# A graph network layer chain: the threshold mask made in the transposed layout, and the check of the entries moved into later stages

### What is the reference?

```python
feat_1 = x @ a[:Fdim]; feat_2 = x @ a[Fdim:]
e = leaky_relu(feat_1 + feat_2.T, 0.2)
att = where(adj > 0, e, NEG_INF)
U = softmax(att, axis=1)
prop_u = U @ x
rowsum = sum(U * 0.5 * U, axis=1)
...                                   # feat from prop_u, x and rowsum, then a soft threshold
pu = U @ feat
...                                   # layer 1 of the chain ends; x = layernorm(x + out)
x = layernorm(x + adj_norm @ (x @ W1) + b1)      # adj_norm from adj + eye
x = layernorm(x + mamba(layernorm(relu(adj @ x @ Wg + bg))))
x = layernorm(x + ...)                # last layer
```

### Which lines change?

The mask is no longer made in the row layout. `adj` alone is transposed; its copy is `mT`. The comparison of `feat_2 > -feat_1` is made in the transposed layout, where `feat_2` is a scalar of the partition (`nf2`) and `feat_1` runs along the free axis (`f1g`, 512 columns for four tiles, broadcast from memory): eight `tensor_scalar` instructions of 128x512 a tile, fp32 in and fp8 out, one group of four tiles ahead (`over`, two buffers). `s1T` is then `mT AND over`, on 32-bit words. The second set of transposes and its four copies on ScalarE are gone. The count of odd entries leaves stage one: it sweeps half of the columns in stage two and a quarter each in stages three and four, for which `adj` is read from memory a second time, and the flag is settled after stage four instead of after stage one. In stage one TensorE now runs its product with `s2T` as one block of 32 after that with `s1T`, and the first low halves of `y1` and `y2` are made all `y1` first. VectorE's loop is unrolled by eight tiles instead of two, and SyncE's is written out.

```diff
@@ -172,12 +172,22 @@
+        over = [s1r[:, :, :].rearrange("p a n -> p (a n)").bitcast(F8).rearrange("p (b i) -> p b i", i=BANK),
+                f2row[:, 0:N].bitcast(F8).rearrange("p (b i) -> p b i", i=BANK)]
+        overw = [o.rearrange("p b i -> p (b i)").bitcast(I32).rearrange("p (b w) -> p b w", w=P) for o in over]
+        f1g = y2b[:, NT - 8:NT, :].rearrange("p t d -> p (t d)").bitcast(F32).rearrange("p (g i) -> p g i", i=BANK)
+        NG = NT // 4
+        CHECK = {"b": (0, N // 2), "c": (N // 2, 3 * N // 4), "d": (3 * N // 4, N)}
         cwrow = s1r[:, 0, 0:2 * DI * KC].bitcast(F32)
         PS = ctx.enter_context(nc.psum_tensor("PS", [P, 8, BANK], F32))
         stS = nc.dram_tensor("scratch_s1T", [NT, P, N], U8).ap()
         stM = nc.dram_tensor("scratch_mT", [NT, P, N], U8).ap()
+        f1d = nc.dram_tensor("scratch_f1", [1, N], F32).ap()
...
@@ -866,29 +877,43 @@
-            q.dma_start(f2d, f2row[0:1, 0:N]).then_inc(S["s_f2d"], 16)
-            def step(it, par, static):
-                if static is None or static < NT - 2:
-                    q.wait_ge(S["a_adjE"], 4 * (it + 1))
-                    q.wait_ge(S["a_s1"], it + 1)
-                    passed(q)
-                    q.dma_start(adjt[:, par, :], adj_rows[bass.ds(it + 2, 1)].rearrange("o p n -> (o p) n")).then_inc(S[f"adj{par}"], 16)
-                q.wait_ge(S["a_s1E"], 4 * (it + 1))
-                passed(q)
-                q.dma_start(stS[bass.ds(it, 1)].rearrange("o p n -> (o p) n"), s1T[:, par, :].bitcast(U8)).then_inc(S[f"a_stS{par}"], 16)
-                q.dma_start(stM[bass.ds(it, 1)].rearrange("o p n -> (o p) n"), mT[:, par, :].bitcast(U8)).then_inc(S[f"a_stM{par}"], 16)
-            step(0, 0, 0)
-            step(1, 1, 1)
-            with q.Fori(1, NT // 2 - 1) as i:
-                step(i * 2, 0, None)
-                step(i * 2 + 1, 1, None)
-            step(NT - 2, 0, NT - 2)
-            step(NT - 1, 1, NT - 1)
+            q.dma_start(f1d, f2row[0:1, 0:N]).then_inc(S["s_f1d"], 16)
+            q.dma_start(f2d, f2row[1:2, 0:N]).then_inc(S["s_f2d"], 16)
+            def group(g):
+                q.dma_start(f1g[:, g % 2, :], f1d[0, g * BANK:(g + 1) * BANK].partition_broadcast(P)).then_inc(S[f"f1_{g % 2}"], 16)
+            q.wait_ge(S["s_f1d"], 16)
+            group(0)
+            group(1)
+            for it in range(NT):
+                par = it % 2
+                if it + 2 < NT:
+                    q.wait_ge(S["a_adjT"], 4 * (it + 1))
+                    q.dma_start(adjt[:, par, :], adj_rows[it + 2]).then_inc(S[f"adj{par}"], 16)
+                if it % 4 == 0 and it // 4 + 2 < NG:
+                    q.wait_ge(S["a_c"], it + 4)
+                    group(it // 4 + 2)
+                q.wait_ge(S["a_adjE"], 4 * (it + 1))
+                q.dma_start(stM[it], mT[:, par, :].bitcast(U8)).then_inc(S[f"a_stM{par}"], 16)
+                q.wait_ge(S["a_s1"], it + 1)
+                q.dma_start(stS[it], s1T[:, par, :].bitcast(U8)).then_inc(S[f"a_stS{par}"], 16)
             for par in range(2):
                 q.wait_ge(S[f"a_stS{par}"], 16 * NT // 2)
                 q.wait_ge(S[f"a_stM{par}"], 16 * NT // 2)
+            def entries(st, it, par, static):
+                if static is None or static >= 2:
+                    q.wait_ge(S[st + "_chk"], it - 1)
+                elif st == "b":
+                    q.wait_ge(S["a_adjT"], 4 * NT)
+                else:
+                    q.wait_ge(S["b_chk" if st == "c" else "c_chk"], NT)
+                passed(q)
+                lo, hi = CHECK[st]
+                q.dma_start(adjt[:, par, 0:hi - lo], adj_rows[bass.ds(it, 1), :, lo:hi].rearrange("o p n -> (o p) n")).then_inc(S[f"{st}_adj{par}"], 16)
...
@@ -907,6 +932,7 @@
+                entries("b", it, par, static)
...
@@ -918,6 +944,7 @@
+                    entries(st, it, par, static)
...
@@ -956,43 +982,39 @@
+                def turned(g):
+                    if not new:
+                        return
+                    if static != 0:
+                        p.wait_ge(S["a_adjE"], 4 * it + (g - 3))
+                    bank = PS[:, 4 + g, :].bitcast(BF16)
+                    for k in range(8):
+                        j = 8 * g + k
+                        ins = p.transpose(bank[:, k * P:(k + 1) * P], tops[:, par, j * P:(j + 1) * P], idb[:])
+                    ins.then_inc(S["a_adjT"], 1)
+                turned(0)
+                turned(1)
                 for g in range(4):
-                    if new:
-                        if static != 0 or g >= 2:
-                            p.wait_ge(S["a_adjE"], 4 * it + g - 1)
-                        bank = PS[:, 4 + g % 2, :].bitcast(BF16)
-                        for k in range(8):
-                            j = 8 * g + k
-                            ins = p.transpose(bank[:, k * P:(k + 1) * P], tops[:, par, j * P:(j + 1) * P], idb[:])
-                        ins.then_inc(S["a_adjT"], 1)
                     if old:
                         if static == 1:
                             p.wait_ge(S["s_y0"], 8 * g + 8)
                         if g == 0:
-                            p.wait_ge(S["a_s1E"], 4 * it)
+                            p.wait_ge(S["a_s1"], it)
                             if static is None or static >= 3:
                                 p.wait_ge(S["a_tail"], it - 2)
                             passed(p)
                         for j in range(8 * g, 8 * g + 8):
                             p.matmul(PS[:, 2 * op, 0:2 * COLS], s1T[:, op, j * P:(j + 1) * P], y1[:, j, :], start=(j == 0), stop=(j == NT - 1))
-                if new:
-                    p.wait_ge(S["a_s1"], it + 1)
-                for g in range(4):
-                    if new:
-                        if static != 0 or g >= 2:
-                            p.wait_ge(S["a_s1E"], 4 * it + g - 1)
-                        bank = PS[:, 6 + g % 2, :].bitcast(BF16)
-                        for k in range(8):
-                            j = 8 * g + k
-                            ins = p.transpose(bank[:, k * P:(k + 1) * P], s1r[:, par, j * P:(j + 1) * P], idb[:])
-                        ins.then_inc(S["a_s1Tp"], 1)
-                    if old:
-                        if g == 0:
-                            p.wait_ge(S["a_s2"], it)
-                            passed(p)
-                        for j in range(8 * g, 8 * g + 8):
-                            ins = p.matmul(PS[:, 2 * op + 1, 0:2 * COLS], s2T[:, op, j * P:(j + 1) * P], y2[:, j, :], start=(j == 0), stop=(j == NT - 1))
+                    if g < 2:
+                        turned(g + 2)
                 if old:
+                    p.wait_ge(S["a_s2"], it)
+                    passed(p)
+                    for j in range(NT):
+                        if static == 1 and j % 8 == 0:
+                            p.wait_ge(S["s_y0"], NT + j + 8)
+                        ins = p.matmul(PS[:, 2 * op + 1, 0:2 * COLS], s2T[:, op, j * P:(j + 1) * P], y2[:, j, :], start=(j == 0), stop=(j == NT - 1))
...
@@ -1091,7 +1112,7 @@
-                s.activation(f2row[:, b * BANK:(b + 1) * BANK], PS[:, b, :], ACT.Copy).then_inc(S["s_fc"], 1)
+                s.activation(f2row[0:2, b * BANK:(b + 1) * BANK], PS[0:2, b, :], ACT.Copy).then_inc(S["s_fc"], 1)
...
@@ -1110,9 +1131,9 @@
-                for t in range(NT):
-                    s.activation(y1[:, t, 0:D], xs[:, t, :], ACT.Copy, scale=Es[:, 0, t:t + 1])
-                    s.activation(y2[:, t, 0:D], xs[:, t, :], ACT.Copy, scale=Es[:, 1, t:t + 1]).then_inc(S["s_init"], 1)
+                for k, y in ((0, y1), (1, y2)):
+                    for t in range(NT):
+                        s.activation(y[:, t, 0:D], xs[:, t, :], ACT.Copy, scale=Es[:, k, t:t + 1]).then_inc(S["s_init"], 1)
...
@@ -1131,15 +1152,7 @@
-                        s.activation(mT[:, par, g * 1024:(g + 1) * 1024], PS[:, 4 + g % 2, :].bitcast(BF16), ACT.Copy, saturate=False).then_inc(S["a_adjE"], 1)
-                if static is None or static < NT:
-                    for g in range(4):
-                        s.wait_ge(S["a_s1Tp"], 4 * it + g + 1)
-                        if g == 0 and (static is None or static >= 2):
-                            s.wait_ge(S[f"a_stS{par}"], (it - par) * 8)
-                            s.wait_ge(S["a_prod"], it - 1)
-                        passed(s)
-                        s.activation(s1T[:, par, g * 1024:(g + 1) * 1024], PS[:, 6 + g % 2, :].bitcast(BF16), ACT.Copy, saturate=False).then_inc(S["a_s1E"], 1)
+                        s.activation(mT[:, par, g * 1024:(g + 1) * 1024], PS[:, 4 + g, :].bitcast(BF16), ACT.Copy, saturate=False).then_inc(S["a_adjE"], 1)
...
@@ -1274,46 +1286,60 @@
-                for t in range(NT):
-                    v.wait_ge(S["s_init"], t + 1)
-                    v.scalar_tensor_tensor(out=y1[:, t, COLS:COLS + D], in0=xs[:, t, :], scalar=Es[:, 0, t:t + 1], in1=y1[:, t, 0:D], op0=ALU.mult, op1=ALU.subtract)
```

(112 more changed lines are left out.)

### What did one profiled run look like?

The page is one execution under the profiler, slowest core; times in us unless marked ns, Lnnn a source line. Parts: engine busy times, 40 slices in busy tenths (PEclk is TensorE's granted clock), DMA queues, the critical chain, the costliest instruction groups (busy, mean ns, idle before and its releaser), DMA issues.

```text
span 1676.4 us, 29749 instructions
## 1 busy us (share of the span) xinstructions
PE 1335.5 (80%) x9426; PEld 955.3 (57%) x9426; DVE 1273.8 (76%) x2058; ACT 723.9 (43%) x1079; POOL 347.4 (21%) x202
## 2 busy tenths in 40 slices
PE   6288988888888999997998997789477766956454
PEld 5177777777776999996887776533133232313122
DVE  3799999999995666664554323699987996898795
ACT  3666756666662111111222255436434723652321
POOL 0000000000000000000000000165645663564562
PEclk8589999999998999998998999889878978987898
DMA  5156655555543434432332222577647864774772
GB/s 181 75 209 233 236 225 225 225 225 225 225 175 131 158 143 152 158 135 101 123 122 94 113 90 98 179 259 255 242 150 262 284 222 167 257 267 164 266 275 88
DMA packets 82397, 310.76 MB, mean 185 GB/s; under 512 B 10521, under 2 KB 19489, under 8 KB 78241
## 3 DMA queue, kind: packets, MB, share of 16 engines
q1 hardware_dynamic: 82338, 310.11, 51.4%
HBM read 273.88 MB, written 36.19 MB: 185 GB/s over the span
## 4 chain that ended last, share of the span: by engine, by line
PE 40%; DVE 24%; issue 23%; ACT 5%; POOL 3%; DMA 2%; DVEq 2%; SPq 0%; ACTq 0%; POOLq 0%
PE PS L1049 9%; PE PS L1012 7%; PE PS L1016 7%; DVE mT L519 4%; DVE y L525 4%; PE PS L994 3%; POOL s2T L487 3%; PE PS L373 3%; DVE s2T L1316 2%; PE PS L332 2%; ACT PS L443 1%; PE PS L381 1%; PE PS L987 1%; DVE s1r L1296 1%; PE PS L1032 1%
## 5 line engine op out<-in xcount | busy, mean ns | idle before, releaser
L373 PE MATMUL PS<-mT,idf 128*128 128x512 f32 x512 | 286.2, 697 | 165.4 <-DVE mT L519 165.4
L487 POOL TENSOR_TENSOR s2T<-feat,adjt 128x1024 f32<-128x1024 f32 x128 | 321.0, 2508 | 420.1 <-DMA adjt<-scratch_bc 212.4
L525 DVE TENSOR_TENSOR_SCAN y<-PS,state,s2T 128x1024 f32<-128x1024 f32 x128 | 299.1, 2338 | 40.8 <-POOL s2T L487 20.8
L373 PEld LDWEIGHTS PS<-mT,idf 128*128 128x128 f32 x512 | 102.1, 215 | 345.4 <-DVE mT L519 250.3
L443 ACT ACTIVATE PS<-y2b,Aneg 128x1024 f32 (+1 forms) x128 | 142.1, 1116 | 249.9 <-DVE y L525 224.8
L1049 PE MATMUL PS<-y,mT 128*128 128x256 f16 x2048 | 244.8, 281 | 4.1 <-DVE y L1445 2.0
L1049 PEld LDWEIGHTS PS<-y,mT 128*128 128x128 fp8e4 x2048 | 204.3, 101 | 35.3 <-issue 5.6
L519 DVE TENSOR_TENSOR mT<-y,adjt 128x1024 f32<-128x1024 f32 x128 | 177.2, 1385 | 19.5 <-PE PS L373 19.5
L1142 ACT ACTIVATE s1T<-PS 128x1024 fp8e4<-128x1024 bf16 x128 | 130.7, 1023 | 134.7 <-PE PS L987 134.7
L994 PE MATMUL PS<-y,s2T 128*128 128x262 f16 x1024 | 151.3, 295 | 8.8 <-DVE s2T L1316 8.7
L1296 DVE SCALAR_TENSOR_TENSOR s1r<-adjt 128x4096 bf16<-128x4096 f32 x32 | 141.6, 4424 | 9.1 <-DVE deg L1334 5.1
(11 more groups left out here) (201 smaller groups left out, 1526.8 us busy)
## 6 DMA issues: line engine op xcount, KB each, us to landing
adjt<-scratch_bc SPq DMA_DIRECT2D x256, 512.0 KB, 4.5
adjt<-in_adj_dram SPq DMA_DIRECT2D x32, 2048.0 KB, 7.7
mT<-scratch_mT SPq DMA_DIRECT2D x96, 512.0 KB, 3.2
scratch_s1T<-s1T SPq DMA_DIRECT2D x32, 512.0 KB, 2.7
scratch_mT<-mT SPq DMA_DIRECT2D x32, 512.0 KB, 3.9
s1T<-scratch_s1T SPq DMA_DIRECT2D x32, 512.0 KB, 3.6
tails<-in_L_gnn_h_dram SPq DMA_DIRECT2D x32, 64.0 KB, 1.7
out_dram<-s1r SPq DMA_DIRECT2D x4, 512.0 KB, 3.8
```

Source lines behind the costliest of these rows:

```text
L373: ins = p.matmul(PS[:, sums_at(h) + b, :], idf[:], hC[i % NHC][:, b * BANK:(b + 1) * BANK], start=False, stop=(n == DS - 1))
L487: g.tensor_tensor(dBu[:, i % 2, :], half(dtu4, a, h), BC[:, i % NB, 0, :], ALU.mult).then_inc(S["m_dBu"], 1)
L525: v.tensor_tensor_scan(hh[:, i % 4, :], decay(i), dBu[:, i % 2, :], state[:, i:i + 1], ALU.mult, ALU.add).then_inc(S["m_h"], 1)
```

### How fast was the old version?

| what | value |
|---|---|
| time, median of 3 runs (lowest, highest) | 1670.99 us (1669.76, 1676.67) |
| the profiled execution's own time / its span | 1678.3 / 1676.4 us |
| busy share of the span: PE, DVE, ACT, POOL | 80%, 76%, 43%, 21% |
| mean granted TensorE clock | 0.905 of full speed |
| sweep that counts entries, L1296, 32 times | 141.6 us, 4424 ns each |
| sweep that forms `s1r`, L1298, 32 times | 143.5 us, 4484 ns each |
| XOR, L1316, 32 times | 39.0 us, 1218 ns each |
| transposes of `s1r`, PE L987, 1024 | 86.9 us |
| copies of transposed `s1r` from PSUM, ACT L1142, 128 | 130.7 us, 1023 ns each |
| products of stage one, PE L977 and L994, 1024 each | 139.3 and 151.3 us |
| products of stage two, PE L1012 and L1016, 1024 each | 119.6 and 117.0 us |
| products of stages three and four, PE L1049, 2048 | 244.8 us |

### What was predicted before the run?

The prediction took VectorE to bound stage one before the change and stage two after it. Its terms, -114 + 42 + 5 + 8 + 3 + 8 = -48 us, gave 1623 us, range 1590 to 1662.

### Faster or slower?

New time over old: 1.042, so slower.

The change made the kernel slower: 1742.5 us median (1736.7 to 1743.7, 4 runs) against 1670.4 us (1666.5 to 1676.7, 4 runs), a ratio of 1.042 with an interval of 1.0389 to 1.0452. Forecast was 1623 us. The two profiled executions have spans of 1734.9 us after and 1676.4 us before, so the traces account for 58.5 of the 72 us between the medians; the one before was itself 8 us above its median.

What follows compares the result with a forecast made beforehand.

Steps and rivals of the forecast that it cites:

- a tile of 9.7 us instead of 13.8: Stage one: VectorE needs about 9.2 us a tile, TensorE about 9.0; with DMA moving 3.2 MB, 9.7 is taken.
- 114 us off: Stage one in all: 131 us off, less about 17 for the first group's compares and the ramp.
- 131 us over 32 tiles: Stage one's steady saving: 32 tiles at 4.1 us each.
- the start and end of the stage: Stage one: the first group's compares and the ramp give back about 17 us.
- The compares were expected at 0.4 us each: Stage one, VectorE: eight compares of 512 at two elements a cycle, 3.2 us together a tile.
- 8.6 us a tile and +42 us: Stage two: half a sweep adds 2.3 us to VectorE's tile, making it VectorE-bound at about 8.6 us, +42 us.
- contention of 8 us in all: The second reading of the entries competes with the mask loads, +8 us.
- a possible half us a tile: Stages three and four: mask loads come half a us late in each tile, 32 us, 8 of it already counted.
- slow compares together with late mask loads: Slower case, chance 0.07: compares at one element a cycle (+48 us) and late mask loads (+24 us) give 1695 us.
- Forecast +5 and +8: Stages three and four: a quarter sweep, 1.2 us a tile, mostly inside the wait for TensorE; +5 and +8 us.
- +3 us for the reduction: End of stage four: the flag's reduction across partitions moves there, +3 us.
- -48 us: Whole kernel: sum of all terms, giving 1623 us; faster had chance 0.87, same 0.06.

### Why was the prediction wrong?

**The main cause.** The kernel went from 1670.4 to 1742.5 us because in stage two, where half of the entry check went, VectorE waits in each of 32 tiles for its piece of `adj` to land: 123.3 us of idle time in the trace. SyncE issues its DMAs in program order, and the issue of this load stands behind that of `h0`, which waits until VectorE has finished the norm of the tile two before. VectorE wants the data 1.2 us after the issue, and they take 5.2 us to land. With that one issue moved ahead of the wait the kernel took 1618.9 us, 0.9684 of the time before (0.9664 to 0.9703): the sign of the result turned on it.

**Stage one: right, in part by luck.** Forecast was a tile of 9.7 us instead of 13.8 and 114 us off; the traces show 10.1 us and 117 us off. Two errors cancel in that: the steady saving was 3.7 us a tile instead of 4.1, so 118 instead of 131 us over 32 tiles, and the start and end of the stage, forecast to give back 17 us, gave back 1. The compares were expected at 0.4 us each, from two `TENSOR_SCALAR` rows that differ by 42 ns for 126 elements, read as two elements a cycle. Eight of them start to end took 3.25 us, 0.4 us each: right. A single one lasts 481 ns; against 223 ns for two elements that is 0.51 ns an element, half of the sweeps' 1.08 (4424 ns for 4096), while the two rows gave 0.33. The 0.4 comes out because neighbouring compares overlap. The Trainium skill, "VectorE: DVE Perf Modes", section "The perf-mode tier table (the rule you actually need)", has `tensor_scalar` at two elements a cycle for fp32 in SBUF; this trace agrees for fp32 in and fp8 out. Stage one is now no longer bound by VectorE alone: the AND waits for ScalarE's copies of the transposed tile, 45.8 us between 100 and 380 us of the span.

**Stage two: the step that failed.** The forecast took the check to cost what VectorE spends on it, 2.3 us a tile, so 8.6 us a tile and +42 us, and booked the second reading as contention of 8 us in all. The traces have +160 us, and 12.3 us a tile. The 8.6 was right as a sum of VectorE's work: with the load issued early a tile took 8.5 us, without the load 8.4 us. What failed is a term that the forecast put at nothing and that is neither work nor bandwidth: how long after its issue the data land, less what VectorE does meanwhile, 5.2 - 1.2 = 4.0 us a tile (123.3 us over 32 tiles are 3.9 each). It could have been read off the diff and the page before. The new function is called at the end of SyncE's step, behind a wait for `b_x1`, which counts the norms; VectorE's step calls the check right after the masks; and the page before gives 7.7 us to landing for 2 MB and 3.2 us for 512 KB.

**Traffic: nearly free.** The forecast gave the mask loads of the later stages a possible half us a tile as a way to end slower. Reading 32 MB more in stage two, issued early, cost 2.8 us of the median (1618.9 against 1616.0 us without it), within the uncertainty. The way to a slower kernel was given as slow compares together with late mask loads; neither came (in stages three and four the products waited 2.2 us in all for a mask), and the way that did come was not on the list.

**Stages three and four: right within 5 us.** Forecast +5 and +8, seen +8.7 and +3.9: the quarter sweep of 1.22 us, 39 us a stage, goes mostly into the time that VectorE waited for ScalarE's `ta` before (in stage three 34.9 us before and 5.6 us after, in stage four 79.0 and 36.1 us).

**The flag: wrong mechanism.** Forecast was +3 us for the reduction. The gap between the last norm and the first scan grew by 13.5 us. With the load issued early, moving the reduction back by a stage changed nothing (1619.8 against 1618.9 us, gap 17.4 us). One small ordinary GpSimd instruction added right behind it took the gap to 4.1 us, so its cause is GpSimd's change of configuration between the reduction and ordinary instructions. It stands in both kernels; before, it fell early in stage two (537.2 to 544.7 us), and no instruction of another engine is shown waiting for it. The scan part itself ran 10.7 us shorter in the trace after than before, and 6 to 12 us shorter in the traces of all variants of the changed kernel; why is open.

**The sum.** The forecast, which has no landing term, was -48 us; the kernel with the early issue came out at -53.5 us. That it comes so near is in part luck: in its trace the gap before the first scan grew by 13.6 us where 3 were forecast, and the scan part ran 10.6 us shorter, which no term had. The place of one issue was worth 124 us (1742.5 against 1618.9), more than the 114 us that the change was expected to gain in stage one.

### What carries over to other kernels?

When a change adds a load, price three things: its bytes, its consumer's work, and the slack between the event that lets it be issued and the moment its consumer wants it. The last comes from the waits that stand ahead of it in the issuing engine's program, including those that belong to other transfers. A double buffer hides little when its refill is queued behind an event just before its use: here 1.2 of 5.2 us. The Trainium skill, "DMA: Bandwidth & Descriptors", section "Rules for kernel authors", says to issue the DMA early and wait on its semaphore late; here that alone was worth 124 us.

### What did the runs show of the hardware?

- In these traces GpSimd makes a change of configuration (`MODIFY_POOL_CONFIG`) between a `PARTITION_ALL_REDUCE` and the next ordinary instruction, and one more between ordinary instructions and the next reduction. From its record to the start of the instruction behind it, the first took 7.5 us in stage two of the kernel before (537.2 to 544.7 us, DMA share 0.41) and 7.5 us in stage three with the small instruction added (843.2 to 850.7 us, DMA share 0.41). It took 13.4 us at the end of stage four with eight row loads of 512 KB in flight (1022.2 to 1035.6 us, DMA share 0.70, with the reduction moved back by a stage and nothing added). The one before the reduction took 6.3 us (837.0 to 843.3 us, DMA share 0.49). The first is not started ahead of the ordinary instruction's waits: in the kernel with the reduction moved back, the reduction ended at 843.7 us and the change stands at 1022.2. The Trainium skill, "GPSIMD Engine Reference", section "2.1 Instruction dispatch", gives about 6 us for the first call to a freshly loaded kernel; the change before the reduction agrees, the one behind it took more, and under traffic twice as much. That the traffic is what lengthens it was not tested by itself.
- The granted TensorE clock was 0.86 on the mean in stage two after the change, a mixture of its levels of 2.4 and 1.2 GHz, where TensorE was busy 263 of 360 us and stood before nearly every tile; before the change it was 0.98, with 232 of 240 us busy, and with the load issued early 1.00, with 151 of 170 us busy (480 to 650 us). The products with `s1T` of that stage, which follow the pause, took 339 ns on the mean and 276 before; those with `s2T` 273 in both. TensorE was not the bound there, so none of the 160 us is put down to it.
